# An explicit index limit on every indirect gather of a product-key memory kernel

## The diff under test

Each gather is given a limit for its indices, `H * NKV - 1` = 131071, the last row of the table, and is told that an index above it is no error: the row of such an index is not copied. All indices of the reference lie at or below the limit. Number, order, shapes, buffers and waits of the gathers stay as they are.

```diff
@@ -267,7 +267,8 @@
                             col = h * TOP + k * SLOTS + s
                             pool.indirect_dma_start(
                                 G[:, slot * SLOTS + s, :], None, kv,
-                                bass.IndirectOffsetOnAxis(idx[:, c, col:col + 1], 0)).then_inc(landed[slot], 16)
+                                bass.IndirectOffsetOnAxis(idx[:, c, col:col + 1], 0),
+                                bounds_check=H * NKV - 1, oob_is_err=False).then_inc(landed[slot], 16)
 
             with pool.Fori(0, B) as n:
                 for c in range(C):
```

## The computation

```python
b, n, d = x.shape                       # 32, 256, 128
q = (x @ Wq).reshape(b, n, HEADS, DIM) * DIM ** (-0.5)
kv_scores, indices = _pk(x, Wq_pk, pk_keys)          # 16 best rows for each token and head
offsets = jnp.arange(HEADS, dtype=indices.dtype) * NUM_KV
ind = indices + offsets[None, None, :, None]         # always below HEADS * NUM_KV = 131072
k = jnp.einsum('bnhk,bnhkd->bnhd', kv_scores, keys_table[ind])
v = jnp.einsum('bnhk,bnhkd->bnhd', kv_scores, values_table[ind])
sim = jnp.einsum('bihd,bjhd->bhij', q, k)            # causal mask, softmax
out = jnp.einsum('bhij,bjhd->bhid', attn, v)
return out.transpose(0, 2, 1, 3).reshape(b, n, HEADS * DIM) @ Wo
```

## Baseline

| | before |
|---|---|
| device time, median of 2 executions | 10571.08 us (10563.43 to 10578.73) |
| span of the profiled execution | 10562.2 us |
| GpSimd busy | 7757.6 us (73%), of it the gathers 7755.7 us |
| TensorE busy, matmul | 7022.6 us (66%) |
| VectorE busy | 5007.9 us (47%) |
| ScalarE busy | 1400.8 us (13%) |
| mean transfer rate | 104 GB/s |

### Its profile

The page is one execution under the profiler, slowest core; times in us unless marked ns, Lnnn a source line. Parts: engine busy times, 40 slices in busy tenths (PEclk is TensorE's granted clock), DMA queues, the critical chain, the costliest instruction groups (busy, mean ns, idle before and its releaser), DMA issues.

```text
span 10562.2 us, 126968 instructions
## 1 busy us (share of the span) xinstructions
PE 7022.6 (66%) x42208; PEld 6209.4 (59%) x42208; DVE 5007.9 (47%) x17628; ACT 1400.8 (13%) x4270; POOL 7757.6 (73%) x8206
## 2 busy tenths in 40 slices
PE   6766666666666666666666666666666666666666
PEld 4656555556555555555565555555566555555665
DVE  2554454454454454454554544544544544544542
ACT  3211111111111111111111111111111111111110
POOL 0677777777777777777777777777777777777777
PEclk7788888888888888888888888888888888887888
DMA  1333333333333333333333333333333333333333
GB/s 57 92 106 106 106 106 106 106 106 106 106 106 106 106 106 106 106 106 106 106 106 106 106 106 106 106 106 106 106 106 106 106 106 106 106 106 106 106 106 101
DMA packets 417009, 1103.04 MB, mean 104 GB/s; under 512 B 132976, under 2 KB 151792, under 8 KB 416240
## 3 DMA queue, kind: packets, MB, share of 16 engines
q0 software_dynamic: 393216, 1074.27, 35.5%
q1 hardware_dynamic: 18448, 13.64, 0.4%
q10 hardware_dynamic: 4576, 5.44, 0.2%
HBM read 1088.62 MB, written 4.19 MB: 103 GB/s over the span
## 4 chain that ended last, share of the span: by engine, by line
POOL 62%; issue 20%; PE 11%; DMA 4%; ACT 1%; POOLq 1%; DVE 1%; ACTq 0%; DVEq 0%
POOL G L268 62%; DMA G<-in_key_value_rows,idx 4%; PE bank L538 4%; PE bank L542 3%; PE bank L583 1%; PE bank L496 1%; POOLq L264 0%; PE bank L510 0%; PE bank L569 0%; PE bank L555 0%; ACT hot L354 0%; PE bank L575 0%; POOLq L265 0%; PE bank L464 0%; PE bank L485 0%
## 5 line engine op out<-in xcount | busy, mean ns | idle before, releaser
L268 POOL DMA_INDIRECT G<-in_key_value_rows,idx x8192 | 7755.7, 947 | 2788.9 <-issue 2718.4
L538 PE MATMUL bank<-diag,G 128*128 128x128 f32 x16384 | 3915.6, 327 | 2535.7 <-DMA G<-in_key_value_rows,idx 2419.4
L538 PEld LDWEIGHTS bank<-diag,G 128*128 128x128 f32 x16384 | 3037.6, 230 | 2834.3 <-DMA G<-in_key_value_rows,idx 2685.1
L542 PE MATMUL bank<-G,diag 128*128 128x128 f32 x16384 | 3756.1, 317 | 0.0
L542 PEld LDWEIGHTS bank<-G,diag 128*128 128x128 f32 x16384 | 3060.6, 233 | 0.5 <-issue 0.5
L767 DVE TENSOR_REDUCE nmax<-bank 128x1 f32<-128x256 f32 (+1 forms) x512 | 183.2, 358 | 4244.4 <-PE bank L555 2162.5
L760 DVE TENSOR_TENSOR diag<-bank,w 128x2048 f32<-128x2048 f32 x512 | 1171.0, 2287 | 98.2 <-issue 97.5
L370 ACT ACTIVATE KT<-bank 128x128 f32<-128x128 f32 x512 | 141.9, 277 | 7011.8 <-PE bank L542 7011.8
L569 PE MATMUL bank<-PT,V 128*128 128x128 f32 x1536 | 341.1, 336 | 214.9 <-ACT PT L376 214.9
L879 DVE TENSOR_TENSOR hot<-hot,bank 128x1600 f32<-128x1600 f32 x256 | 466.1, 1821 | 8.9
L883 DVE TENSOR_REDUCE rowf<-hot 128x32 f32<-128x1600 f32 x256 | 465.9, 1820 | 8.8
(11 more groups left out here) (117 smaller groups left out, 5334.7 us busy)
## 6 DMA issues: line engine op xcount, KB each, us to landing
G<-in_key_value_rows,idx POOLq DMA_INDIRECT x8192, 2.8
G<-in_adj SPq DMA_DIRECT2D x32, 256.0 KB, 2.9
out_x<-y SPq DMA_DIRECT2D x64, 64.0 KB
keys_bd<-in_pk_keys_t ACTq DMA_DIRECT2D x4, 128.0 KB, 3.0
wqpk_sb<-in_L_ffn_Wq_pk ACTq DMA_DIRECT2D x1, 512.0 KB, 4.2
wq_sb<-in_L_ffn_Wq ACTq DMA_DIRECT2D x1, 512.0 KB, 4.9
wo_sb<-in_L_ffn_Wo ACTq DMA_DIRECT2D x1, 512.0 KB, 6.0
we_sb<-in_L_gnn_e_weight ACTq DMA_DIRECT2D x1, 64.0 KB, 2.0
```

What stands on the lines that cost most here:

```text
L268: pool.indirect_dma_start(G[:, slot * SLOTS + s, :], None, kv, bass.IndirectOffsetOnAxis(idx[:, c, col:col + 1], 0)).then_inc(landed[slot] ...
L538: nc.tensor.matmul(kv_ps[:, 0:128], G[:, at, 0:D], diag[:, h % 2, s, :], start=(s == 0), stop=(s == TOP - 1), skip_group_check=True)
L542: last = nc.tensor.matmul(kv_ps[:, 128:256], diag[:, h % 2, s, :], G[:, at, D:2 * D], start=False, stop=(s == TOP - 1), skip_group_check=True)
```

## A guess before measuring

The prediction took GpSimd's gather stream to bound the kernel: 10,571 + 8,192 x 0.010 = 10,653 us, with next to nothing for the added instruction. It forecast 10,650 us, between 10,540 and 11,500 us.

## On the chip

Run time went up by 4.0%.

| | before | after |
|---|---|---|
| device time, median of 2 executions | 10571.08 us | 10991.44 us (10988.19 to 10994.68) |
| span of the profiled execution | 10562.2 us | 10986.4 us |
| GpSimd busy | 7757.6 us | 8180.2 us |
| TensorE busy, matmul | 7022.6 us | 7230.3 us |
| VectorE busy | 5007.9 us | 5006.2 us |

The kernel is slower: the ratio of after to before is 1.040, with a 95% interval of 1.0383 to 1.0416.

The account below looks back on a forecast made before the run.

Parts of the forecast that it names:

- What bounds the kernel: GpSimd's stream of 8,192 gathers, one starting every 1.25 us, sets the end; one nanosecond more per gather is 8.2 us.
- slack: TensorE has time to spare beside the gathers: it idles 2,419 us waiting for gathered rows.
- The instruction that carries the limit: Perhaps one more small instruction in GpSimd's queue per gather, fitting under the running gather and costing next to nothing.
- The price of the limit inside the gather: Inside the 947 ns of each gather, comparing 128 indices many at a time adds some 10 ns.
- the same time within 2%: Case for the whole kernel's time: a change of at most 2%, given a chance of 0.54.
- The way to the slower side: Descriptor writing branches row by row, 95 ns a gather, about 11,350 us; slower by over 2% had chance 0.42.

## Review

### Why the prediction was right and wrong

**The main cause.** An indirect gather that is given a limit for its indices takes 51 ns longer than one without (998 against 947 ns), although no index is ever beyond the limit. The 8,192 gathers stand end to end on GpSimd and set the end of the kernel, so 8,192 x 51.6 ns = 423 us come out at the end, of 424 us by which the span grew. Three runs show it. With the limit on every gather but its register set once, ahead of the loop, the kernel stayed at 10990.6 us and the gather at 998 ns. With a small register instruction ahead of each gather and a limit on only one in 256, it took 10567.1 us, as before; the gathers with the limit took 1.00 to 1.02 us there and their neighbours 0.94 or 0.95 us. And gathers alone, with nothing of the kernel beside them, took 946 ns without and 998 ns with a limit. What happens in those 51 ns is inside one instruction, and no run looks there.

**What bounds the kernel: right.** The prediction said that the stream of gathers bounds the kernel, at one every 1.25 us, and that each nanosecond added to a gather is 8.2 us at the end. By that rate 51.6 ns are 423 us, which is what was measured. TensorE took up its part in slack: it waited 218 us longer for gathered rows and was busy 208 us longer, and all idle time before the gathers grew by only 3.8 us (2788.9 to 2792.7), so neither moved the end.

**The instruction that carries the limit: right in price, wrong in place.** The prediction held that one more small instruction ahead of each gather costs next to nothing, since every fourth gather already had two of them and the same pause. So it was: the register move of 29 ns left the pause at 0.30 us, and taking it away gained nothing. It was expected to run under the gather before it. The chain of waits shows that it starts 0.02 us after that gather has ended, inside the pause, which is 0.30 us with or without it. The instructions ahead of every fourth gather stood there before the change too: one gather ended at 5001.07 us, and the first of the two instructions behind it started at 5001.09 us. Something other than the queue's small instructions sets the length of the pause.

**The price of the limit inside the gather: the step that failed.** The prediction took 10 ns for comparing 128 indices many at a time, and so came to 10,650 us and to the same time within 2% as the likeliest case. The term measured 51 ns, five times as much. The error was to look only for a cost that goes with the indices. It divided 947 ns by 128 rows and got 7.4 ns a row, as if a gather were made of its rows. Gathers alone show that it is not: without a limit, 16 indices took 841 ns and 128 took 946 ns. So 112 further indices cost 105 ns, 0.94 ns each, and most of a gather's time was there at every size that was run. The Trainium skill, "DMA: Bandwidth & Descriptors", section "Anatomy of one DMA — SWDGE (gpsimd) path", calls descriptor generation small and variable and says that many descriptors can be emitted before their added cost shows; the trace agrees in part, since 105 ns for 112 indices are a small share of 946 ns, but even the 16 indices from 16 to 32 already show 21 ns (841 to 862 ns). The limit is of the same build: at 16 indices it already costs 38 ns, and between 16 and 128 only 14 ns are added. That the estimate of 10 ns came near that small part is luck, as it was worked out from no row. The 38 ns that are there at every size, which alone are 8,192 x 38 = 311 us or 2.9%, had no term in the sum.

**The way to the slower side: right side, wrong mechanism.** It was a branch row by row, at a tenth of 7.4 ns for each of 128 rows, 95 ns in all and about 11,350 us. A price for each row would have left 12 ns (an eighth of 95) at 16 indices, and 38 ns were measured. The time of 10,991 us lay inside the range of 10,540 to 11,500 us, which was wide because no trace had a gather with a limit in it; that it fell inside does not bear out the mechanism. One point could have warned: 26 ns a gather were enough to leave the 2%, and the sum had no room for a fixed price.

**Silent or an error.** The wording of the change points to leaving rows out in silence. That is the cheaper of the two: with the same limit and an index beyond it called an error, the gather took 1012 ns and the kernel 11104.0 us. No index was beyond the limit in any run, so what a row left out costs is not measured.

### What to carry to other kernels

When one instruction runs thousands of times back to back on the engine that sets the end, an option on it has to be priced as a fixed cost for each issue and not only by the elements that it looks at: here 51 ns, of which 38 ns were there at 16 indices, cost 4% of the kernel. If the program itself keeps the indices inside the table, leave the limit off such a stream; whoever needs a guard gets it cheaper, by 14 ns a gather, with rows left out in silence than with an error. Before pricing an option from a trace, measure the instruction alone at two sizes, in rows of one kind, since dividing its time by its elements says nothing of what is fixed.

### What the runs showed of the hardware that was not expected

- A gather of 16 rows costs GpSimd nearly as much as one of 128: 841 and 946 ns, each with a pause of about 0.30 us ahead of it. The Trainium skill, "DMA: Bandwidth & Descriptors", section "SWDGE vs HWDGE vs iDMA", says that software on GpSimd computes the descriptors of this path; that the 38 ns of a limit are time of that software would fit, but no run here looks inside.
- A gather takes longer right after one of another kind or size. In rows of 48 of one kind, the first two gathers without a limit at 64 indices, behind a row with 128 indices and a limit, took 926 and 927 ns against a median of 899 ns. With kinds and sizes in turn, 128 indices took 972 ns in the median without a limit, against 946 ns in a row, and 1013 against 998 ns with a silent one. In the whole kernel a gather with a limit among 255 without took 1.00 to 1.02 us, while the one without a limit right behind it was not lengthened (0.94 or 0.95 us). Why is left open.
- Register instructions of 29 to 34 ns in GpSimd's queue ran in the pause between gathers and did not lengthen it: 8,192 additions of 34 ns are 279 us of instructions, and the kernel took 10567.1 us with them against 10565.6 us without (the median of 13 further executions of the kernel before).
- TensorE's mean granted clock was lower where the gathers were slower: 0.830 over the whole kernel before, 0.807 with the silent limit and 0.800 with the limit as an error. Its matmuls with the gathered rows lengthened by 7 ns from the first to the second. Its waits for rows grew at the same time, so this cost nothing at the end.
